# Graph attention and a two-of-eight expert layer: order of the first loads, which queue loads the expert weights, and the number of send buffers

## The diff under test

The number of send buffers RB goes from 4 to 8, and with it the turn of the loops of DVE, PE and POOL from 4 steps to 8; FIRST goes from 12 to 16. ACT's loop keeps 4 steps a turn. Three tiles move to storage that the expert layer uses again. The loads of the expert weights move from SP to ACT, two before its first work and two in each of its steps 0 to 5. On SP the first adjacency load comes ahead of the second x load and the small inputs, and the projection's weights get a semaphore of their own. DVE takes the statistics of graph 0 before it copies the constants. The memset of `rows` is gone. SP's loop begins at graph 2 in place of 8.

```diff
-RB = 4
+RB = 8
-        FIRST = 12
+        FIRST = 16
...
             load_x(0, 0)
-            sp.dma_start(Wsb[:], Wm).then_inc(s["small_in"], 16)
-            sp.dma_start(a_sb[:], ...).then_inc(s["small_in"], 16)
+            sp.dma_start(Wsb[:], Wm).then_inc(s["gnn_in"], 16)
+            sp.dma_start(a_sb[:], ...).then_inc(s["gnn_in"], 16)
+            load_adj(0, 0)
             load_x(1, 1)
-            sp.dma_start(Wg_sb[:], Wg).then_inc(s["small_in"], 16)
             sp.dma_start(b1_rows[:], ...).then_inc(s["small_in"], 16)
             sp.dma_start(b2_rows[:], b2).then_inc(s["small_in"], 16)
+            sp.dma_start(Wg_sb[:], Wg).then_inc(s["small_in"], 16)
...
-            load_weights(0)
-            load_weights(1)
-            for g in range(E):
+            for g in range(2):
                 load_graph(g, g)
-                if g + 2 < E:
-                    load_weights(g + 2)
-            with sp.Fori(E, G - 3, 2) as g:
+            with sp.Fori(2, G - 3, 2) as g:
...
-            pool.memset(weigh[:], 1.0)
-            pool.memset(rows[:], 0.0).then_inc(s["ident_zero"], 1)
+            pool.memset(weigh[:], 1.0).then_inc(s["ident_zero"], 1)
...
             pe.wait_ge(s["consts_made"], 1)
-            pe.wait_ge(s["small_in"], 96)
+            pe.wait_ge(s["gnn_in"], 32)
             nc.tensor.transpose(bank[0][:, 0:P], Wsb[:], ident[:]).then_inc(s["wt_ps"], 1)
+            pe.wait_ge(s["small_in"], 64)
...
             nc.scalar.preload_act_table_set("natural_log_exp_and_others")
-            act.wait_ge(s["wt_ps"], 1)
-            nc.scalar.activation(WT[:], bank[0][:, 0:P], ACT.Copy).then_inc(s["wt_sb"], 1)
+            def load_weights(e):
+                act.dma_start(W1s[:, e * H:(e + 1) * H], W1[e]).then_inc(weights_in[e], 16)
+                act.dma_start(W2s[:, e * C:(e + 1) * C, :], ...).then_inc(weights_in[e], 16)
+            for e in range(2):
+                load_weights(e)
+            act.wait_ge(s["ident_zero"], 1)
...
             def first_layer(i, j):                                  # ACT
+                if isinstance(i, int) and i + 2 < E:
+                    load_weights(i + 2)
...
+                if isinstance(i, int) and i == 1:
+                    act.wait_ge(s["wt_ps"], 1)
+                    nc.scalar.activation(WT[:], bank[0][:, 0:P], ACT.Copy).then_inc(s["wt_sb"], 1)
                 if isinstance(i, int) and 1 <= i <= E:
                     split_weights(i - 1)
...
-            dve.wait_ge(s["consts_made"], 1)
-            dve.tensor_copy(ident16[:], ident[:])...
...
+            def take_constants(): ...        # the same copies
+            def take_projection(): ...
...
                     if not isinstance(g, int) or g >= RB:
-                        dve.wait_ge(rows_sent[rb], (g - rb) * 16)
+                        dve.wait_ge(rows_sent[rb], (g - rb) * (T * K * 16 // RB))
...
                 if on(i, 0, G + 4):
                     moments(i, b)
+                if isinstance(i, int) and i == 0:
+                    take_constants()
+                if isinstance(i, int) and i == 1:
+                    take_projection()
```

More of the change, by code:

```diff
@@ L44 @@
 SEMAPHORES = """
-    consts_made step9_made ident_zero small_in wt_ps wt_sb wa_ps wa_sb wrep_ready
+    consts_made step9_made ident_zero gnn_in small_in wt_ps wt_sb wa_ps wa_sb wrep_ready
     ln1_stats ln2_stats moments_ready log_ready root_ready newton1 newton2 rstd_ready
@@ L94, in build @@
         Waug = sb("Waug", [P, D + 1])
-        Wsb = sb("Wsb", [P, D])
-        WT = sb("WT", [P, P])
         a_sb = sb("a_sb", [P, 2])
@@ L113, in build @@
         rows = sb("rows", [P, RB, T, K, ROW])
-        xnT = sb("xnT", [P, 2, N])
         lg = sb("lg", [P, 2, T, E])
@@ L177, in build @@
         adj_sb = tmp("adj_sb", [P, 2, T, N])
+        xnT = tmp("xnT", [P, 2, N])
+        Wsb = tmp("Wsb", [P, D])
+        WT = tmp("WT", [P, P])
         stat = tmp("stat", [P, 2, 2, T, 6])
@@ L283, in load_adj @@
                              ).then_inc(adj_in[b], 16)
[L285 to L289, removed]
             load_x(0, 0)
-            sp.dma_start(Wsb[:], Wm).then_inc(s["small_in"], 16)
-            sp.dma_start(a_sb[:], a.rearrange("(k o) x -> o (k x)", k=2), allow_slow_non_contiguous=True).then_inc(s["small_in"], 16)
+            sp.dma_start(Wsb[:], Wm).then_inc(s["gnn_in"], 16)
+            sp.dma_start(a_sb[:], a.rearrange("(k o) x -> o (k x)", k=2), allow_slow_non_contiguous=True).then_inc(s["gnn_in"], 16)
+            load_adj(0, 0)
             load_x(1, 1)
-            sp.dma_start(Wg_sb[:], Wg).then_inc(s["small_in"], 16)
             sp.dma_start(b1_rows[:], b1.rearrange("e (c p) -> (e c) p", p=P)).then_inc(s["small_in"], 16)
             sp.dma_start(b2_rows[:], b2).then_inc(s["small_in"], 16)
+            sp.dma_start(Wg_sb[:], Wg).then_inc(s["small_in"], 16)
             sp.dma_start(bg_rep[:], bg.rearrange("(o e) -> o e", o=1).to_broadcast([P, E])).then_inc(s["small_in"], 16)
             def load_graph(g, c):
-                load_adj(g, c % 2)
+                if not isinstance(g, int) or g >= 1:
+                    load_adj(g, c % 2)
                 if not isinstance(g, int) or g >= 1 and g + 1 < G:
                     load_x(g + 1, (c + 1) % 2)
-            load_weights(0)
-            load_weights(1)
-            for g in range(E):
+            for g in range(2):
                 load_graph(g, g)
-                if g + 2 < E:
-                    load_weights(g + 2)
-            with sp.Fori(E, G - 3, 2) as g:
+            with sp.Fori(2, G - 3, 2) as g:
                 for c in range(2):
@@ L450, in send_rows @@
                 if not isinstance(g, int) or g >= RB - 1:
-                    pool.wait_ge(rows_sent[n], (g + 1 - n) * 16)
+                    pool.wait_ge(rows_sent[n], (g + 1 - n) * (T * K * 16 // RB))
                     alone(pool)
@@ L677, in _ @@
             nc.scalar.preload_act_table_set("natural_log_exp_and_others")
-            act.wait_ge(s["wt_ps"], 1)
-            nc.scalar.activation(WT[:], bank[0][:, 0:P], ACT.Copy).then_inc(s["wt_sb"], 1)
+            def load_weights(e):
+                act.dma_start(W1s[:, e * H:(e + 1) * H], W1[e]).then_inc(weights_in[e], 16)
+                act.dma_start(W2s[:, e * C:(e + 1) * C, :], W2_chunks[:, e * C:(e + 1) * C, :]
+                              ).then_inc(weights_in[e], 16)
+            for e in range(2):
+                load_weights(e)
+            act.wait_ge(s["ident_zero"], 1)
             def roots(u, b, step):
@@ L816, in _, with take_constants, take_projection @@
         def _(dve):
-            dve.wait_ge(s["consts_made"], 1)
[L818 to L827, removed]
+            def take_constants():
+                dve.wait_ge(s["consts_made"], 1)
+                dve.tensor_copy(ident16[:], ident[:]).then_inc(s["wrep_ready"], 1)
+                dve.tensor_copy(base[:], base0[:]).then_inc(s["base_init"], 1)
+            def take_projection():
+                dve.wait_ge(s["wa_ps"], 1)
+                dve.tensor_scalar(Waug[:, D:D + 1], bank[1][:, 0:1], 1.0 - SLOPE, None, ALU.mult).then_inc(s["wrep_ready"], 1)
+                dve.tensor_copy(Waug[:, 0:D], Wsb[:]).then_inc(s["wa_sb"], 1)
+                dve.tensor_copy(wa2[:], bank[1][:, 1:2].to_broadcast([P, P])).then_inc(s["wrep_ready"], 1)
+                dve.wait_ge(s["bias_ps"], 1)
+                dve.tensor_copy(bT[:], bank[2][:, 0:E * C + E]).then_inc(s["bias_sb"], 1)
+                dve.wait_ge(s["wa_sb"], 1)
+                dve.wait_ge(s["base_init"], 1)
             def xg(g, t):
```

## What the kernel has to compute

```python
def layernorm(x): ...            # over the last axis, eps 1e-5, no affine part

def gnn(x, adj, W, a):           # x: 32 graphs x 256 nodes x 128
    h = einsum('bni,io->bno', x, W)
    src, dst = h @ a[:128, 0], h @ a[128:, 0]
    e = src[:, :, None] + dst[:, None, :]
    e = where(e >= 0, e, 0.2 * e)
    attention = softmax(where(adj > 0, e, -9e15), axis=2)
    return attention @ h

def ffn(x, Wg, bg, W1, b1, W2, b2):        # 8192 tokens, 8 experts, top 2
    top_w, top_i = top_k(x @ Wg + bg, 2)
    top_w = softmax(top_w)
    w = sum(one_hot(top_i, 8) * top_w[..., None], axis=1)
    out = 0
    for e in range(8):
        out += w[:, e:e+1] * (gelu(x @ W1[e] + b1[e]) @ W2[e] + b2[e])
    return out

x = x + gnn(layernorm(x), adj, W, a)
x = x + ffn(layernorm(x), Wg, bg, W1, b1, W2, b2)
```

## Where the time went without the edit

| what | before |
|---|---|
| time, median of 3 runs | 543.73 us (543.2 to 544.18) |
| the profiled execution's own time, and its span | 544.72 us, 543.0 us |
| DVE busy | 418.8 us (77%) |
| PE busy | 416.3 us (77%) |
| POOL busy | 350.3 us (65%) |
| ACT busy | 325.9 us (60%) |
| ACT busy tenths in slices 1 to 4 (a slice is 13.6 us) | 3 8 9 8 |
| DVE busy tenths in slices 13 to 18 | 9 9 5 8 4 5 |
| DMA busy tenths in slices 13 to 18 | 4 4 9 1 9 1 |
| POOL, L477, share of the chain that ended last | 12% |

### One profiled run, no edit

How to read it: one execution, slowest core, us unless ns; L and a number is a source line. 1 busy time by engine, 2 the same in 40 slices (tenths; PEclk the granted TensorE clock), 3 DMA queues, 4 the chain that set the end, 5 groups by cost and what they waited for, 6 DMA issues and landing times.

```text
span 543.0 us, 10288 instructions
## 1 busy us (share of the span) xinstructions
PE 416.3 (77%) x2395; PEld 341.7 (63%) x2395; DVE 418.8 (77%) x1564; ACT 325.9 (60%) x773; POOL 350.3 (65%) x366
## 2 busy tenths in 40 slices
PE   1777778777786866389999989999999999992000
PEld 0556657666665755367888878888888888871000
DVE  2679998999999958458888878888888888871445
ACT  3898788888888856155666555556666655550000
POOL 5544776767677656675777767777777677777000
PEclk9988899898989878569999999999999999998555
DMA  7731343344334491914788777776676767720798
GB/s 200 222 109 59 109 133 103 102 108 125 102 102 118 129 148 41 314 66 186 249 278 291 268 259 243 254 250 221 227 247 227 258 245 257 245 99 0 282 374 271
DMA packets 66920, 102.13 MB, mean 188 GB/s; under 512 B 9159, under 2 KB 45685, under 8 KB 65856
## 3 DMA queue, kind: packets, MB, share of 16 engines
q1 hardware_dynamic: 47136, 45.94, 28.6%
q10 hardware_dynamic: 10656, 38.80, 20.0%
q0 software_dynamic: 9088, 16.94, 9.9%
HBM read 35.64 MB, written 26.93 MB: 115 GB/s over the span
## 4 chain that ended last, share of the span: by engine, by line
PE 21%; POOL 13%; issue 13%; DMA 10%; DVE 5%; ACT 1%; POOLq 1%; ACTq 0%; SPq 0%; DVEq 0%
POOL expert_out L477 12%; DMA Wstage<-expert_out 4%; DMA routed_rows<-rows,slot 3%; PE bank L649 3%; PE bank L651 3%; PE bank L630 3%; PE bank L650 3%; PE bank L632 3%; PE bank L631 3%; DMA expert_out<-Wstage 2%; PE bank L620 2%; POOL routed_rows L462 1%; PE bank L638 1%; DVE X L1149 1%; DVE X L1151 1%
## 5 line engine op out<-in xcount | busy, mean ns | idle before, releaser
L477 POOL DMA_INDIRECT expert_out<-Wstage x156 | 186.7, 1197 | 65.5 <-issue 55.9
L462 POOL DMA_INDIRECT routed_rows<-rows,slot x128 | 129.7, 1013 | 58.7 <-issue 38.9
L788 ACT ACTIVATE Wstage<-bank,bT 128x512 f32<-128x512 f32 x156 | 104.4, 687 | 1.4 <-PE bank L632 0.6
L1121 DVE TENSOR_TENSOR gTl<-Wstage,gTh 128x1024 fp32r<-128x1024 f32 x78 | 96.5, 1238 | 2.7
L794 ACT ACTIVATE Wstage<-bank,bT 128x512 f32<-128x512 f32 x39 | 26.9, 690 | 99.0 <-PE bank L651 99.0
L1119 DVE CAST gTh<-Wstage 128x1024 fp32r<-128x1024 f32 x78 | 62.6, 803 | 23.9 <-ACT Wstage L788 23.9
L630 PE MATMUL bank<-xTh,W1now 128*128 128x512 f32 x156 | 65.3, 418 | 0.0
L649 PE MATMUL bank<-gTh,W2now 128*128 128x512 f32 x156 | 64.6, 414 | 0.0
L632 PE MATMUL bank<-xTh,W1now 128*128 128x512 f32 x156 | 61.8, 396 | 0.0
L631 PE MATMUL bank<-xTl,W1now 128*128 128x512 f32 x156 | 61.4, 394 | 0.0
L651 PE MATMUL bank<-gTh,W2now 128*128 128x512 f32 x156 | 61.3, 393 | 0.0
(11 more groups left out here) (148 smaller groups left out, 962.9 us busy)
## 6 DMA issues: line engine op xcount, KB each, us to landing
W1now<-W1hl ACTq DMA_DIRECT2D x37, 512.0 KB
W2now<-W2hl ACTq DMA_DIRECT2D x37, 512.0 KB, 3.7
Wstage<-routed_rows SPq DMA_DIRECT2D x39, 260.0 KB, 3.7
adj_sb<-in_adj_dram SPq DMA_DIRECT2D x32, 256.0 KB, 2.9
Wstage<-expert_out SPq DMA_DIRECT2D x8, 1024.0 KB, 9.0
X<-in_x_dram SPq DMA_DIRECT2D x32, 128.0 KB, 2.7
Wstage<-in_L_ffn_W_dram SPq DMA_DIRECT2D x16, 256.0 KB, 4.2
out_dram<-X SPq DMA_DIRECT2D x8, 512.0 KB, 6.9
```

Source lines behind the costliest of these rows:

```text
L462: pool.indirect_dma_start(xs, bass.IndirectOffsetOnAxis(ap=slot[:, b, t, k:k + 1], axis=0), rows[:, b, t, k, :], None).then_inc(rows_sent[ ...
L477: pool.indirect_dma_start(ytok, bass.IndirectOffsetOnAxis(ap=xt[:, b, q, D + 1:D + 2].bitcast(I32), axis=0), ys[:, i % YRING, q, :], None, ...
L788: nc.scalar.activation(g_sb[:, c, :], U[c][:], ACT.Gelu, bias=bT[:, bass.ds(e * C + c, 1)]).then_inc(s["gelu_done"], 1)
L1121: dve.tensor_tensor(gTl[:, b, c, :], g_sb[:, c, :], gTh[:, b, c, :].bitcast(F32), ALU.subtract).then_inc(s["g_lo"], 1)
```

## Timing with the edit

Faster: a run takes 1.6% less time than it did.

The changed kernel takes 535.23 us (median of 4, 531.48 to 536.24) against 543.74 us in the same comparison (median of 4). The ratio is 0.9843, with a 95% interval of 0.9805 to 0.988: 1.6% faster. Times are medians over all executions and ratios leave out single slow ones, so a ratio can differ from the quotient of its two medians in the third digit.

The account below looks back on a forecast made before the run. It took POOL's sends of expert results to set the end, and summed 543.7 - 9.9 (DVE's waits) - 0.5 (start) - 1 (loop turns) = 532.3 us. It predicted 533 us, allowing for some remaining burst, range 526 to 540.

Parts of the forecast that it names:

- The wait of DVE: Late in the graph layer: with eight buffers all 9.9 us of DVE's four waits for sends to land go.
- The path to the end: Expert layer: POOL's evenly paced sends of expert results, 12% of the chain, set the end; an earlier first send ends it earlier.
- 7.9 us of idling: POOL late in the graph layer: it gets back its starved gaps of 4.82 and 3.05 us, so it can follow DVE.
- the 4.47 us: POOL's wait for DVE's first expert result after its last graph send at 249.58 us; POOL could give up part of it.
- The start: Start of the kernel: graph 0's statistics, at 9.24 us, can run some 4 us earlier; 0.5 us booked as gain.
- ACT's issues: Early steps: two loads a step cost ACT 0.9 us in four or five busy steps, about 4 us, taking back most.
- The loop: Loops with eight steps a turn: fewer loop turns may give 1 us.

## Looking back

### Why the prediction was right in direction and size, and where it was not

**What made the kernel faster is the number of send buffers.** The kernel before with eight buffers and nothing of the new loads took 534.36 us, the changed kernel with four buffers and short loops 545.01 us, against 544.25 us for the kernel before. With four buffers DVE stood 9.9 us (before) and 9.4 us (new loads alone) waiting for sends to land that were caught in a burst of DMA; with eight it stood none. The burst is still there: a send takes 10.9 us to land in it against 2.8 us outside. The sends were not made faster, they were given four more graphs to land in. That the change came out near the forecast is in part luck. In the profiled executions DVE's last write of a graph into a send buffer came 9.05 us earlier, made up of 12.6 us won in the burst (9.9 us were booked) and 3.5 us lost ahead of it, most of it at a jump back that the forecast did not have.

**The wait of DVE (forecast: all 9.9 us go).** Held. The stretch from graph 25 to graph 31 became 12.6 us shorter (42.6 to 30.0 us), 2.7 us more than the waits. Over this same work (166 and 167 matmuls) TensorE was granted a mean clock of 0.73 of full speed before and 0.86 after, between its two levels of 1.2 and 2.4 GHz, and was busy for 23.89 us before and 21.05 us after. An engine that idled less had the better clock here, and that fits the 2.7 us, but no run separates it.

**The path to the end (forecast: POOL sets the end, and gives up its 7.9 us of idling and part of the 4.47 us).** The idling went as forecast: POOL's two gaps fell to 0.17 us each, and the 4.47 us that it waited for DVE's first expert result fell to 0.64 us. But the step that POOL sets the end failed. The kernel before has this in its page, the shares of the chain that ended last:

```profile
PE 21%; POOL 13%; issue 13%; DMA 10%; DVE 5%; ACT 1%; POOLq 1%; ACTq 0%; SPq 0%; DVEq 0%
```

TensorE's share is the larger one. In the expert layer, from the start of its first matmul (237.33 us) to the end of its last (491.62 us), TensorE was busy for 251.38 of 254.29 us and POOL for 189.06. In the changed kernel it was 252.16 and 192.33 of 254.58 us, though the chain there gives POOL 26% and TensorE 2%. TensorE sets the pace of the expert layer, and POOL's sends follow. In the six kernels measured here the layer took TensorE 254.3 to 255.8 us, and its first matmul came 7.7 to 7.9 us after DVE's write of the last graph, with four buffers and with eight (7.69 us in the kernel before and in the changed one). So what DVE wins at its last graph is what the kernel wins. DVE came 9.05 us earlier there and TensorE's first expert matmul too, POOL's first expert send 9.3 us and its last 9.8 us. POOL's last sends of the graph layer came only 5.6 us earlier (249.58 to 243.98 us), as from 232 us on it waited for no other engine: its own sends were its limit there. That cost the expert layer nothing, since POOL had 4.47 us of waiting to give.

**The start (forecast: statistics 4 us earlier, ACT's issues take about 4 us of it back, 0.5 us left).** The 0.5 us did not come, and the mechanism was another, so this step failed. The statistics of graph 0 did move from 9.24 to 4.56 us. ACT's issues of loads cost it nothing that shows. Timeline of the changed kernel:

```profile
21.67 0.51 ACT L724 ACTIVATE p_sb<-relu_sb,nmax 128x256 f32<-128x256 f32 x1
21.68 0.33 ACTq L673 DMA_DIRECT2D Wstage<-in_L_ffn_W_dram  x1
22.05 0.45 ACTq L674 DMA_DIRECT2D Wstage<-in_L_ffn_W_dram  x1
```

ACT's sequencer issues a load while ACT computes an activation that it was given before; from the normalisation of graph 2 to that of graph 3 ACT took 5.94 us in the kernel before and 5.68 us in the changed one, with those two issues in it. What took the 4.7 us back was data that landed late, as the start of the changed kernel shows:

```profile
4.56 0.48 DVE L841 BATCH_NORM_STATS2 stat<-X 128x6 f32<-128x128 f32 x2 [4.56 <-DMA X<-in_x_dram]
...
7.16 0.45 PE L482 MATMUL bank<-ident,Wsb 128*128 128x128 f32 x1 [7.16 <-DMA a_sb<-in_L_gnn_a_dram]
...
9.99 0.49 DVE L841 BATCH_NORM_STATS2 stat<-X 128x6 f32<-128x128 f32 x2 [2.96 <-DMA X<-in_x_dram]
...
11.56 0.31 PE L484 MATMUL bank<-ident,b_rows 32*128 32x32 f32 x1 [3.96 <-DMA bg_rep<-in_L_ffn_bg_dram]
```

With ACT issuing weight loads from 0.84 us on beside SP's loads, DVE had to wait 2.96 us for graph 1's x, and TensorE 3.96 us for the last small input, which still stands ahead of the projection. A load of x issued in the first 10 us took 7.1 us to land (median of three) against 2.3 us in the kernel before. The order of the loads and the queue of the weights changed together, and no run parts them. The normalisation of graph 1 then came at 15.21 us, later than the 14.83 us of before. DVE's write of graph 0 came at 35.80 us, and at 33.73 us before. With the new loads alone the kernel took 545.01 us, 1.0018 times the time of before (0.9992 to 1.0044). The lesson is to judge an earlier start by the second item of work, not by the first.

**The loop (forecast: fewer turns give 1 us).** This step failed, since a cost was missed: one jump back over eight steps took 3.52 us of DVE with nothing to wait for. Jumps back over four steps, in the kernel before, stopped DVE for some 0.2 us each. From its write of graph 17 to that of graph 18, DVE took 9.4 to 9.9 us in the three kernels with the eight-step jump there and 5.7 to 6.3 us in the others. The stop was gone in the kernel that writes out 24 steps and goes through the loop once, with no jump back. The longer loop gave about as much back: with four buffers, eight-step turns took 545.08 us and four-step turns 545.01 us, so the term is near zero in place of 1 us. TensorE stood still on nothing that the profile shows for 5.0 us with eight-step turns and 9.2 us with four-step turns, which would cover the stop; that this is where it comes from is not shown. The Trainium skill, "Runtime: NRT & Kernel Launch", section "Instruction fetch mechanics", says that instructions are fetched ahead in sequence, and that a taken branch to a target outside the small window held on the engine has to fetch it by DMA first. By that rule a short body is still at hand at the jump and a long one is not. The traces agree, with 0.2 us and 3.5 us, and in the changed kernel two instruction packets moved between 144 and 150 us. The kernel without a jump moved as many such packets in all (53, and 51 in the changed one), so only their place speaks for the rule. The stop comes in all three kernels with this jump and in none of the three without it; that it is the fetch is argued, not shown.

**The size.** 543.7 less 9.9 us is 533.8 us. The 1.5 us booked for start and turns did not come. The measured ratio puts the changed kernel between 533.1 and 537.2 us (0.9805 and 0.988 times 543.74). The forecast of 533 us with 526 to 540 was near, on the strength of one term, and that term was itself mis-sized: the stretch of the burst became 12.6 us shorter in place of 9.9, and the missed stop took some 3 us of it back.

**What the long loop still costs.** Written out to step 24, the kernel took 527.19 us, some 8 us less than the 535.23 us of the changed kernel (each against a kernel before that took 543.7 to 544.3 us). About 3.5 us of that is the stop. For the rest, DVE's writes are set beside those of the kernel that has only the eight buffers (534.36 us), as both write graph 17 at 136.46 us. The kernel without a jump was 3.9 us ahead at graph 18, and 7.1 us ahead at graph 25. TensorE's granted clock from 139 to 186 us was 1.00 in it and 0.89 to 0.93 in the five others (0.89 in the changed kernel), so the full clock with no stop in this stretch fits the further gain, but no run separates it. That kernel also writes out ACT's steps 16 to 23, so what a written-out step saves over a loop step, and on which engine, stays open.

### What to carry to other kernels

Where a producer waits for "landed" and not for "issued", count buffers by the landing time in the worst burst (10.9 us here), not by the usual one (2.8 us), and look for the engine's wait in the stretch of the burst alone. Moving the first work ahead pays only if the second item's data and every other input of the first dependent chain also come earlier. When more buffers lengthen a loop's body, look in the trace for an "issue" stop at each jump back; writing the steps out gave some 8 us here, near what the buffers gave (10 us). An engine's share of the chain that ended last does not say who sets the pace: read its busy time in the stretch beside it, here 99% for TensorE and 74 to 76% for POOL.

### What the runs showed of the hardware

- A jump back over a body of eight steps stopped DVE for 3.5 to 3.75 us and TensorE for 3.7 to 5.1 us in three kernels; over four steps the stops were 0.2 us on DVE and 1.75 to 1.99 us on TensorE (four jumps of the kernel before). TensorE's stops are not all the jump's: at the first entry of a loop, with no jump, it stood 0.8 to 1.6 us in the kernel before and in the three with eight-step jumps.
- Two loads of 0.33 and 0.45 us issued by ACT's sequencer in a step did not lengthen ACT's step (5.68 us, against 5.94 us without them), in a stretch where ACT had no idle time.
- In the burst of seven writes of 260 KB of padding rows, indirect sends took 10.9 us to land in place of 2.8 us.
